# One core, embedding + gated attention + routed FFN: products of the high parts first, a shorter record, a new order in the first and last batch

## What was changed

- Products with the high part as data come first, as a function of their own (`embed_hi`, `qk_hi`, `ff1_hi`, `ff2_hi`, `project_hi`), which waits for the high part alone; the product with the low part follows (`..._lo`). The number of products is the same.
- The record is y, weight and token number (258 instead of 514 numbers). base is a tile of its own. The result no longer contains base: the indirect DMA adds it to the output's rows (`compute_op=ALU.add`).
- The last two batches read their records into tiles of their own, and the last batch's result too. In the last step the projection of batch 15 comes ahead of the FFN of batch 14; GpSimd takes some subtractions; the last FFN product goes through all of one half of the slots, then the other, with a store after each.
- In the first batch the loads come in another order, the weights g are split after the first product of the batch, w_o and w_1 later in the step, and the embedding's products stand between the transposes.

```diff
-WEIGHT, TOKEN = 2 * D, 2 * D + 1
-REC = 2 * D + 2
+WEIGHT, TOKEN = D, D + 1
+REC = D + 2
...
-        base = rec[:, :, D:2 * D]
-        sel = sb("sel", [P, SLOT_TILES, REC])
+        base = sb("base", [P, TILES, D])[:, :, :]
+        x2 = base
+        by_slot = sb("by_slot", [P, SLOT_TILES * (REC + D)])
+        sel = by_slot[:, 0:SLOT_TILES * REC].rearrange("p (k n) -> p k n", n=REC)
+        final = by_slot[:, SLOT_TILES * REC:].rearrange("p (k n) -> p k n", n=D)
+        late_records = [rows[:, SLOT_TILES * i:SLOT_TILES * (i + 1), 0:REC] for i in range(2)]
+        late_final = h[:, 0:SLOT_TILES, :]
...
+        def mm2(eng, o, data, w, start, weights_left):
+
+            for i in range(2):
+                l, r = (w[i], data) if weights_left else (data, w[i])
+                m = eng.matmul(o, l, r, start=start and i == 0, stop=False, skip_group_check=True)
+            return m
...
             sp.wait_ge(gathered[TILES - 1], 16)
-            sp.dma_start(bv_raw, a["b_v"]).then_inc(s_const, 16)
+            sp.dma_start(raw_v, a["w_v"]).then_inc(s_stage["v"], 16)
+            sp.dma_start(bv_raw, a["b_v"]).then_inc(s_b_v, 16)
+            sp.dma_start(first_row["v"], a["w_v"][0, 0, :].partition_broadcast(P)).then_inc(s_first_row["v"], 16)
+            sp.dma_start(raw_g, a["w_g"]).then_inc(s_stage["g"], 16)
+            sp.dma_start(first_row["g"], a["w_g"][0, 0, :].partition_broadcast(P)).then_inc(s_first_row["g"], 16)
+            sp.dma_start(late[:, :], a["late"]).then_inc(s_const, 16)
+            sp.dma_start(all_rows[:, :, :].rearrange("p a n -> p (a n)"), a["rows"].partition_broadcast(P)).then_inc(s_const, 16)
+            sp.dma_start(raw_o, a["w_o"]).then_inc(s_stage["o"], 16)
             for dst, src in ((bo_all, "b_o"), (b2_all, "b_2")):
-                sp.dma_start(dst[:, :], a[src][0, :].partition_broadcast(P)).then_inc(s_const, 16)
-            sp.dma_start(raw_v, a["w_v"]).then_inc(s_stage["v"], 16)
-            sp.dma_start(raw_g, a["w_g"]).then_inc(s_stage["g"], 16)
-            sp.dma_start(first_row["v"], a["w_v"][0, 0, :].partition_broadcast(P)).then_inc(s_first_row["v"], 16)
-            sp.dma_start(first_row["g"], a["w_g"][0, 0, :].partition_broadcast(P)).then_inc(s_first_row["g"], 16)
-            sp.dma_start(all_rows[:, :, :].rearrange("p a n -> p (a n)"), a["rows"].partition_broadcast(P)).then_inc(s_const, 16)
-            sp.dma_start(late[:, :], a["late"]).then_inc(s_const, 16)
-            sp.dma_start(raw_o, a["w_o"]).then_inc(s_stage["o"], 16)
+                sp.dma_start(dst[:, :], a[src][0, :].partition_broadcast(P)).then_inc(s_bias_rows, 16)
...
-                if not (isinstance(b, int) and b == 0):
+                if isinstance(b, int) and b >= BATCHES - 2:
+                    waits += [(gathered[t], 16 * (BATCHES + 1)) for t in range(TILES)]
+                elif not (isinstance(b, int) and b == 0):
                     waits += [(sems["ys_ps"], b), (s_final_put, b * 16 * SLOT_TILES)]
                 apart(sp, *waits)
-                sp.dma_start(sel[:, :, :], by_rank[0:TOP, :].rearrange("(k p) n -> p k n", p=P)).then_inc(s_sel, 16)
-
+                sp.dma_start(record(b), by_rank[0:TOP, :].rearrange("(k p) n -> p k n", p=P)).then_inc(s_sel, 16)
+
+            load_selected(0)
             store_base(0)
-            load_selected(0)
-            with sp.Fori(1, BATCHES) as b:
+            with sp.Fori(1, BATCHES - 2) as b:
+                load_selected(b)
                 store_base(b)
-                load_selected(b)
+            load_selected(BATCHES - 2)
+            store_base(BATCHES - 2)
+            store_base(BATCHES - 1)
+            load_selected(BATCHES - 1)
...
-                after_apart(pool, ("token", b, 0), ("weight", b, 0), ("base", b, TILES - 1), ("slot", b, 0))
+                after_apart(pool, ("token", b, 0), ("weight", b, 0), ("y", b, TILES - 1), ("slot", b, 0))
...
+            def put_rows(b, k):
+                pool.indirect_dma_start(
+                    out, bass.IndirectOffsetOnAxis(ap=record(b)[:, k, TOKEN:TOKEN + 1].bitcast(mybir.dt.uint32), axis=0),
+                    result_rows(b)[:, k, :], None, compute_op=ALU.add,
+                ).then_inc(s_final_put, 16)
+
+            def split_hidden(b, g):
+                after(pool, "hid_hi", b, g)
+                item(pool, "hid_lo", b, g - 1)
+                done(pool.tensor_tensor(hid[1][:, g, :], act[:, g % 2, :], f32(hid[0][:, g, :]), ALU.subtract), "hid_lo")
...
+            split_hidden(BATCHES - 2, 0)
             root(2, BATCHES - 1)
             put_token(BATCHES - 1)
+            split_hidden(BATCHES - 2, 2)
+            pool.wait_ge(s_y_hi, 1)
+            pool.tensor_tensor(y_split[1], y, f32(y_split[0]), ALU.subtract).then_inc(s_y_lo, 1)
+            split_hidden(BATCHES - 2, 3)
+            put_final(BATCHES - 3)
             scatter(BATCHES - 1)
             put_final(BATCHES - 2)
-            put_final(BATCHES - 1)
+            stored(pool, BATCHES - 1)
+            sel_loaded(pool, BATCHES - 1)
+            for k in range(SLOT_TILES):
+                after(pool, "final", BATCHES - 1, k)
+                put_rows(BATCHES - 1, k)
...
-                stored(sc, b - 1)
-                scattered(sc, b - 1)
+                after(sc, "y", b)
...
-                    done(ve.scalar_tensor_tensor(final[:, k, :], ps[:, 6, half(k)], sel[:, k, WEIGHT:WEIGHT + 1],
-                                                 sel[:, k, D:2 * D], ALU.mult, ALU.add), "final")
+                    done(ve.tensor_scalar(final[:, k, :], ps[:, 6, half(k)], record(b)[:, k, WEIGHT:WEIGHT + 1], None,
+                                          ALU.mult), "final")
+
+            def last_result(b):
+                sel_loaded(ve, b)
+                after(ve, "h_plus", b)
+                for k in range(SLOT_TILES):
+                    ve.wait_ge(s_last_ff2, k + 1)
+                    done(ve.tensor_scalar(late_final[:, k, :], ps[:, 2 + k, half(k)],
+                                          record(b)[:, k, WEIGHT:WEIGHT + 1], None, ALU.mult), "final")
...
+            def embed_hi(b, t, bank=1):
+                after(pe, "rows_hi", b, t)
                 if t == 0:
                     after(pe, "gate", b - 1)
                 if t == 2 and bank == 1:
                     after(pe, "h", b, 0)
                 for c in range(EC):
-                    m = mm3(pe, ps[:, bank, half(t)], both(rowsT, lambda x: x[:, t % 2, tok(c)]),
-                            both(w_proj, lambda x: x[:, c, :]), c == 0, c == EC - 1)
+                    mm2(pe, ps[:, bank, half(t)], rowsT[0][:, t % 2, tok(c)],
+                        both(w_proj, lambda x: x[:, c, :]), c == 0 and t % 2 == 0, False)
+
+            def embed_lo(b, t, bank=1):
+                after(pe, "rows_lo", b, t)
+                for c in range(EC):
+                    m = pe.matmul(ps[:, bank, half(t)], rowsT[1][:, t % 2, tok(c)], w_proj[0][:, c, :],
+                                  start=False, stop=(c == EC - 1), skip_group_check=True)
...
+            def qk_hi(b):
+                after(pe, "zT_hi", b)
+                after(pe, "zT_lo", b, 0)
+                for c in range(DC):
+                    mm2(pe, ps[:, 0, :], zT[0][:, c, :], both(w_qk, lambda x: x[:, c, :]), c == 0, True)
+
+            def qk_lo(b):
                 after(pe, "zT_lo", b)
                 for c in range(DC):
-                    m = mm3(pe, ps[:, 0, :], both(w_qk, lambda x: x[:, c, :]),
-                            both(zT, lambda x: x[:, c, :]), c == 0, c == 1)
+                    m = pe.matmul(ps[:, 0, :], w_qk[0][:, c, :], zT[1][:, c, :], start=False, stop=(c == 1),
+                                  skip_group_check=True)
...
+            def last_ff2(b):
+                for k in range(SLOT_TILES):
+                    pe.wait_ge(s_last_seed, k + 1)
+                    for g in range(FC // 2):
+                        for i, products in ((0, (0, 1)), (1, (0,))):
+                            after(pe, ("hid_hi", "hid_lo")[i], b, g)
+                            for f in (2 * g, 2 * g + 1):
+                                slots = slice(TOP * (f % 2) + P * k, TOP * (f % 2) + P * k + P)
+                                for j in products:
+                                    m = pe.matmul(ps[:, 2 + k, half(k)], hid[i][:, g, slots], w_2[j][:, f, :],
+                                                  start=False, stop=(f == FC - 1 and i == 1), skip_group_check=True)
+                    m.then_inc(s_last_ff2, 1)
...
-            for t in range(TILES):
-                rows_T(0, t, FIRST_ROWS[t])
-                if t < TILES - 1:
-                    for _ in range(3):
-                        m = pe.matmul(ps[:, 4, :], ones[:, :], lq[0][:, :], start=True, stop=True)
+            rows_T(0, 0, FIRST_ROWS[0])
+            for _ in range(3):
+                pe.matmul(ps[:, 4, :], ones[:, :], lq[0][:, :], start=True, stop=True)
```

(176 more changed lines are left out.)

219 lines of the change are left out of this document (119 added, 100 removed).

## The program it belongs to

```python
h = embed(x) * 16                       # 4 tables of widths 256, 64, 16, 4, each projected to 256
u = ln(ln(h)) ; qk = silu(u @ Wqk.T + bqk); v = silu(u @ Wv.T + bv); gate = silu(u @ Wg.T + bg)
quad_q, lin_q, quad_k, lin_k = rope(qk * gamma + beta)
attn = relu(quad_q @ quad_k.T / 64 + bias) ** 2          # inside groups of 64 tokens
out = gate * (attn @ v + lin_q @ (lin_k.T @ v) / n)
h = h + ln(out @ Wo.T + bo)
y = ln(h); s = y @ w_router             # per batch of 512 tokens the 256 highest scores are routed
upd = sigmoid(s) * (gelu(y[top] @ W1 + b1) @ W2 + b2)
out = h + y ; out[top] += upd           # all in float32
```

## The kernel as it stood

| what | value |
|---|---|
| time of the profiled execution | 818.63 us |
| its span | 816.8 us |
| TensorE matmuls busy | 768.8 us (94%), 5214 instructions |
| TensorE idle in 0 to 100 us | 17.8 us |
| TensorE idle in 100 to 750 us | 7.7 us |
| TensorE idle in 750 to 817 us | 22.6 us |
| VectorE / ScalarE / GpSimd busy | 590.8 / 609.6 / 289.7 us |
| mean granted TensorE clock | 0.969 |

### Profiler output for the unedited kernel

The page is one execution under the profiler, slowest core; times in us unless marked ns, Lnnn a source line. Parts: engine busy times, 40 slices in busy tenths (PEclk is TensorE's granted clock), DMA queues, the critical chain, the costliest instruction groups (busy, mean ns, idle before and its releaser), DMA issues. The chain is left out here.

```text
span 816.8 us, 16521 instructions
## 1 busy us (share of the span) xinstructions
PE 768.8 (94%) x5214; PEld 692.0 (85%) x5214; DVE 590.8 (72%) x1558; ACT 609.6 (75%) x1128; POOL 289.7 (35%) x335
## 2 busy tenths in 40 slices
PE   7887999999999999999999999999999999999765
PEld 6577798998989898898989898898889899897765
DVE  4576769687786868777686968777686967777371
ACT  3664869787787978788786978788696978778242
POOL 2212415233341525334351524334251523434023
PEclk9798899999999999999999999999999999999888
DMA  5410211313120221213020122212021121312012
GB/s 178 165 53 8 81 52 47 105 35 116 32 92 26 73 77 47 103 34 116 24 99 28 50 100 47 103 34 93 30 82 61 47 103 34 116 29 97 26 40 91
DMA packets 25865, 56.60 MB, mean 69 GB/s; under 512 B 3891, under 2 KB 12659, under 8 KB 25844
## 3 DMA queue, kind: packets, MB, share of 16 engines
q0 software_dynamic: 9920, 32.88, 13.2%
q1 hardware_dynamic: 15924, 23.45, 8.7%
HBM read 26.86 MB, written 29.46 MB: 69 GB/s over the span
## 5 line engine op out<-in xcount | busy, mean ns | idle before, releaser
L404 POOL TENSOR_TENSOR rstd<-arg,neg_half 128x4 f32<-128x4 f32 x48 | 59.3, 1235 | 325.6 <-DVE arg L813 198.0
L427 POOL DMA_INDIRECT by_rank<-rec,slot x64 | 62.7, 980 | 66.4 <-ACT rec L535 40.3
L278 PE MATMUL ps<-ys_hi,w_hi 128*128 128x256 f32 x256 | 75.6, 295 | 10.1 <-DVE ys_lo L851 10.1
L586 ACT ACTIVATE act<-ps,early 128x256 f32<-128x256 f32 x128 | 53.0, 465 | 36.6 <-PE ps L280 31.6
L395 POOL DMA_INDIRECT rows<-in_table,ids_now x68 | 72.0, 1058 | 19.0 <-issue 18.2
L278 PE MATMUL ps<-w_o_hi,v_or_gated_hi 128*128 128x256 f32 x256 | 73.9, 289 | 2.7 <-issue 2.7
L1243 PE MATMUL ps<-w_hi,hid_hi 128*128 128x256 f32 x256 | 72.5, 283 | 3.8 <-DVE hid_lo L856 3.8
L280 PE MATMUL ps<-w_o_lo,v_or_gated_hi 128*128 128x256 f32 x256 | 74.0, 289 | 0.0
L279 PE MATMUL ps<-w_o_hi,v_or_gated_lo 128*128 128x256 f32 x256 | 74.0, 289 | 0.0
L1284 PEld LDWEIGHTS ps<-attnT,v 128*128 128x128 f32 x512 | 68.2, 194 | 5.5
L1243 PE MATMUL ps<-w_lo,hid_hi 128*128 128x256 f32 x256 | 72.2, 282 | 0.0
(11 more groups left out here) (176 smaller groups left out, 2642.1 us busy)
## 6 DMA issues: line engine op xcount, KB each, us to landing
sel<-by_rank SPq DMA_DIRECT2D x16, 514.0 KB, 3.7
out<-rec SPq DMA_DIRECT2D x16, 512.0 KB, 2.9
rec<-in_w_w SPq DMA_DIRECT2D x4, 512.0 KB, 7.5
rows<-in_table,ids_now POOLq DMA_INDIRECT x68, 3.8
by_rank<-rec,slot POOLq DMA_INDIRECT x64
late<-in_late SPq DMA_DIRECT2D x1, 640.0 KB
v<-in_w_v SPq DMA_DIRECT2D x1, 512.0 KB, 5.7
v<-in_w_g SPq DMA_DIRECT2D x1, 512.0 KB, 6.5
```

The lines of the kernel that those rows point to most:

```text
L278: eng.matmul(o, lhs[0], rhs[0], start=start, stop=False, skip_group_check=shared)
L404: done(pool.tensor_tensor(rstd[i][:, :], arg[i][:, :], neg_half[:, :], ALU.pow), f"rstd{i}")
L427: pool.indirect_dma_start(by_rank, bass.IndirectOffsetOnAxis(ap=slot[:, t:t + 1].bitcast(mybir.dt.uint32), axis=0), rec[:, t, :], None,).t ...
L586: done(sc.activation(act[:, g % 2, TOP * (f % 2):TOP * (f % 2) + TOP], ps[:, 5 + 2 * (g % 2), half(f)], ACT.Gelu_apprx_tanh, bias=b_1[:, f ...
```

## Timing with the edit

New time over old: 0.9602, so faster.

The changed kernel takes 783.04 us (median of 4 runs, 780.83 to 786.78), the kernel before 815.66 us on the same chip (814.26 to 817.92). The ratio is 0.9602, 95% interval 0.9558 to 0.9647. That is 32.6 us less, where 14 us were forecast. The profiled executions have spans of 779.0 and 816.8 us.

A forecast was written before the change was run, and what follows sets the result against it. TensorE was taken as the limit in the middle, with looser ends. Gains of 3 (middle), 4 (first batches), 5 (last batch) and 2 us (final stores) sum to 14 us, from 814.8 to 801 us, range 791 to 810.

The forecast's parts named there:

- All gaps of TensorE in the middle are 7.7 us, so nothing large can come from there; I count 3 us.: Steady batches, 100 to 750 us: TensorE busy 99.15 of 100 us; issuing high-part products early fills low-part waits, gaining 3 us.
- The halved record only relieves DMA and ScalarE, which do not bound in the middle.: Steady batches: the shorter record relieves only engines that do not bound there; no gain of its own was counted.
- 4 us from the first stretch.: 20 to 40 us and next stretches: reordered loads, later weight splits and embedding between transposes gain 4 us; TensorE idles 3.6.
- 5 us from the last batch's order and 2 us from the stores at the end.: Last batch: earlier projection starts its serial chain sooner, 5 us; record load no longer behind batch 14's store, net 2 us.
- Slower if the accumulating stores took several times longer: Output stores taking several times the plain one's 3.73 us would delay every batch's record loads; slower had chance 0.06.
- The other slower case: New ScalarE and VectorE order delays gated and zT 1 us each in 14 steady batches: about 822 us; slower had chance 0.06.

## Review

### Why the prediction was wrong in size

The direction was right, and the terms for the middle, the first batches and the last batch were too small: 3 us forecast and 11.9 measured, 4 and 9.8, 5 + 2 and 16.2. These measured parts come from one trace of each kernel, 816.8 and 779.0 us long.

The main cause of the gain is that the products of the high parts are issued before the low parts exist. Put alone into the old kernel, with every group in its old place, this gives 800.2 us where the kernel before took 818.44 on the same chip: a ratio of 0.9777 or 18.2 us, more than half of the 32.6. (This kernel also had the attention products inside the groups of tokens ahead of those with kv in two of four quarters.) With every group of the changed kernel waiting for its low part again, it took 808.45 us where the kernel before took 817.24: only 8.8 us of gain were left.

**"All gaps of TensorE in the middle are 7.7 us, so nothing large can come from there; I count 3 us." This step failed.** That early issue fills the waits for low parts was right; the size was not. A period is the time from one batch's first QK product to the next batch's. In the 13 middle periods the change gained 11.9 us, more than the 6.8 us of idle time that the profile showed there. The bound was wrong because a matmul of 256 columns is shown 0.28 us long while the next one starts after 0.12 us. A wait for the low part of the FF input moved the next start to 0.71 us after the one ahead; the profile called 0.42 of it idle, and 0.59 was lost. It came once in every batch, 7.7 us in the 13 periods. That is two thirds of the 0.86 us by which the median period fell (46.35 to 45.49 us); another 0.16 us lies between the two products with kv, whose starts were 0.31 us apart and are 0.23 in two of four quarters. What is left, 0.1 us, I did not isolate; the old kernel with early issue alone has a median period of 45.43 us. Nor did the 3 us follow from the bound: of the 6.8 us shown idle 5.6 were behind that low part and 1.2 behind one load of the record, and all of them went.

**"The halved record only relieves DMA and ScalarE, which do not bound in the middle." Nearly right.** In the old kernel with early issue alone the middle is 1.0 us longer than in the changed one, and two waits for the load of the long record, 1.0 and 1.3 us, lie in it.

**"4 us from the first stretch." Too small.** The first two batches became 9.8 us shorter. The term was read from one slice of 20 us. Early issue alone took 3.5 us of them (125.6 to 122.1 us), all after the first QK product. The start of that product goes with the order of loads: 29.6 to 30.3 us in five traces with the old order, 23.1 to 26.2 us in three with the new one. That this shortens the whole kernel is not shown: with only the old order of loads put back it took 785.35 us, a ratio that cannot be told from the changed kernel's, though its one trace had 7 us more in the first two batches. The embedding between transposes and the later splits were not tried alone.

**"5 us from the last batch's order and 2 us from the stores at the end." The mechanism was right, the size was not.** From the last batch's first QK product to the end it was 88.0 us and became 71.8, a gain of 16.2. The traces of two more kernels lie on the way. Early issue alone took the old kernel from 88.0 to 85.4 us. The changed kernel with only the projection of the last batch put back behind the FFN had 78.6 us: 6.8 us for the parts that were not run alone (the short record and records of their own, batch 13's last FF products moved, subtractions on GpSimd, picking products tile by tile). The place of the projection is the last 6.8 us; moved alone in the old kernel it was worth 4.2 us. The stores at the very end gave little: from the last FF product to the end it was 9.8 us and is 8.9 us, where 2 us were forecast.

**"Slower if the accumulating stores took several times longer" than the plain ones. It did not happen.** Such a store landed 3.9 us after its issue, the plain one 2.4 us (medians), and in the middle periods TensorE waits for no load of a record. The other slower case, the inputs of the projection and of the QK product (gated, zT) late by 1 us in each of 14 batches, was put at about 822 us; 14 us more than 801 is 815, so its figure does not follow. It did not happen either: the period became shorter.

A half clock of TensorE (its granted clock at 1.2 instead of 2.4 GHz) was a rival cause, since the time at it fell with the change from 50.8 to 15.6 us over the whole span. In the old kernel 30 matmuls without use in the waits of the last batch cut the half clock there from 23.5 to 10.9 us, and the kernel took 816.13 us, a ratio of 0.9984 (0.9967 to 1.0001), with a last stretch 1.2 us shorter. So of the last batch's 16.2 us the clock explains little. For the first two batches, where the time at half clock fell from 27.3 to 10.2 us, it was not tried, and there this rival stands. In the middle the granted clock was 1.00 before and after, so it has no part in the 11.9 us.

### What to carry to other kernels

Where a busy engine's instructions overlap, judge its waits by the distance from start to start against that of an undisturbed stream, not by the idle time shown; a bound from idle time is too low by what the modelled end hides in each wait (here 0.17 us of 0.59). In a product split into high and low parts, two thirds of the work needs the high part only: give it a wait of its own, and the subtraction disappears behind it (here the distance fell from 0.71 to 0.11 us). Only then can producers and consumers be placed close together: the new order with the old waits had a period of 46.97 us, the old order 46.35. In the last batch, put first the work that a serial chain hangs on, and fill the chain with what is left of the batch ahead.

### What the runs showed of the hardware

- The issue of an accumulating indirect store holds GpSimd much longer than that of a plain one. First the kernel before, then the changed one (duration in ns: min/median/max):

```profile
L439 POOL DMA_INDIRECT out<-final,sel x32: 960/984/1278, 136.7 to 810.9; - x32
```

```profile
L470 POOL DMA_INDIRECT out<-by_slot x28: 1576/1660/1781, 126.1 to 757.2; - x28
```

  A median of 1660 instead of 984 ns for the same 128 rows. The length of the data is not what counts here: the plain indirect store of the record, whose rows became half as long, took 971 ns before and 973 after. GpSimd, busy 40% of the span, has the room.
- The low clock stood where TensorE waited long, and not in the steady batches. With the same 5214 matmuls the time at half clock was 50.8 us before and 15.6 us after, all of it in the first 100 us and the last 65, where the kernel before has its longest waits, up to 3.2 and 3.8 us. In the changed kernel with the waits for low parts put back, the 13 middle periods held 11.7 us of idle time in 26 waits of 0.4 to 0.5 us, and the granted clock there was 1.00.
- TensorE can be busy for all of a stretch by the profile (591.4 of 591.4 us) in the changed kernel, with 4188 matmuls. In the kernel before the 4189 matmuls of the same 13 periods show 596.5 us of busy time at the same granted clock, so about 5 us of that busy time was stall.
